# Unread products of constants put into four waits of TensorE

**Trace summary.** The page is one execution under the profiler, slowest core; times in us unless marked ns, Lnnn a source line. Parts: engine busy times, 40 slices in busy tenths (PEclk is TensorE's granted clock), DMA queues, the critical chain, the costliest instruction groups (busy, mean ns, idle before and its releaser), DMA issues.

```text
span 522.5 us, 9793 instructions; the slowest of 8 cores (503.2 to 522.5 us)
## 1 busy us (share of the span) xinstructions
PE 479.3 (92%) x3976; PEld 263.8 (50%) x3976; DVE 355.5 (68%) x534; ACT 311.4 (60%) x451; POOL 160.9 (31%) x128
## 2 busy tenths in 40 slices
PE   0799959889999999999999799779999999999996
PEld 0333444455656656565656478434444444444444
DVE  1588688888787868687989549896666544443224
ACT  2569768765867867677878684664343434333232
POOL 0000063342241515051424231034454544343212
PEclk9889978878888888889999899689999999999999
DMA  7999944001405032141211242013111111111111
GB/s 213 325 338 333 310 43 102 9 1 21 145 3 164 3 86 80 37 130 27 59 29 50 93 151 82 1 32 93 47 61 40 62 41 61 40 42 60 41 61 60
DMA packets 22844, 46.74 MB, mean 89 GB/s; under 512 B 8768, under 2 KB 11328, under 8 KB 21776
## 3 DMA queue, kind: packets, MB, share of 16 engines
q1 hardware_dynamic: 22800, 46.13, 28.6%
HBM read 34.93 MB, written 8.42 MB: 83 GB/s over the span
## 4 chain that ended last, share of the span: by engine, by line
PE 78%; DVE 13%; ACT 3%; DMA 3%; issue 2%; SPq 0%; DVEq 0%; ACTq 0%
PE ps L831 31%; PE ps L610 9%; PE ps L639 6%; PE ps L679 4%; PE ps L680 4%; PE ps L561 3%; PE ps L566 3%; PE ps L703 3%; PE ps L711 3%; PE ps L705 3%; PE ps L684 2%; DMA xT<-x 2%; DVE area L1243 2%; PE ps L643 2%; PE ps L534 2%
## 5 line engine op out<-in xcount | busy, mean ns | idle before, releaser
L831 PE MATMUL ps<-area,WH 128*128 128x512 f16 (+1 forms) x528 | 153.8, 374 | 0.2 <-DVE area L1364 0.2
L1027 POOL TENSOR_TENSOR area<-area 128x1024 f16<-128x1024 f32 x24 | 51.7, 2153 | 153.7 <-ACT area L952 153.7
L831 PE MATMUL ps<-area,WL 128*128 128x512 f16 (+1 forms) x264 | 98.7, 374 | 0.0
L1226 DVE TENSOR_REDUCE mxp<-ps 128x1 f32<-128x512 f32 x128 | 82.1, 682 | 14.2 <-PE ps L643 12.4
L952 ACT ACTIVATE area<-area 128x1024 f16<-128x1024 f32 x64 | 67.6, 1057 | 26.5 <-PE ps L711 24.9
L831 PEld LDWEIGHTS ps<-area,WH 128*128 128x128 f16 x528 | 51.7, 98 | 55.4 <-issue 1.6
L944 ACT ACTIVATE area<-ps 128x512 f32<-128x512 f32 x128 | 70.5, 589 | 13.1 <-PE ps L684 6.2
L1243 DVE TENSOR_TENSOR area<-area 128x1024 f16<-128x1024 f32 x40 | 53.7, 1343 | 18.5 <-ACT area L952 16.9
L1084 POOL TENSOR_TENSOR yT<-xrT,xT 128x512 f32<-128x512 f32 (+1 forms) x32 | 40.0, 1250 | 80.9 <-DVE xrT L1380 80.9
L1378 DVE TENSOR_TENSOR xrT<-area,yT 128x512 f32<-128x512 f32 (+1 forms) x33 | 34.2, 1035 | 39.8 <-ACT yT L1001 38.4
L679 PE MATMUL ps<-area 112*128 112x512 f16 x128 | 53.9, 421 | 3.4 <-DMA area<-max_row 3.3
(11 more groups left out here) (168 smaller groups left out, 765.8 us busy)
## 6 DMA issues: line engine op xcount, KB each, us to landing
xT<-x SPq DMA_DIRECT2D x16, 1024.0 KB, 15.3
xT<-x_own SPq DMA_DIRECT2D x8, 1024.0 KB, 7.7
out<-yT SPq DMA_DIRECT2D x31, 256.0 KB, 2.4
xT<-W SPq DMA_DIRECT2D x8, 512.0 KB, 5.0
WL<-w_qk SPq DMA_DIRECT2D x1, 1792.0 KB, 22.0
area<-bias_vectors SPq DMA_DIRECT2D x16, 96.0 KB, 3.1
area<-area SPq DMA_DIRECT2D x24, 64.0 KB, 2.1
area<-bias_vectors SPq DMA_DIRECT2D x16, 48.0 KB, 6.6
```

What stands on the lines that cost most here:

```text
L831: mm = pe.matmul(bank(n % 4)[:, 0:z - a], wp[:, k, e * P:(e + 1) * P], gp[s][:, k, a:z], start=(k == 0 and l == 0), stop=(k == TB - 1 and ...
L1027: nc.gpsimd.tensor_tensor(Plo[j % 2], P32[j % 2], Phi[j % 2], ALU.subtract).then_inc(lo_pool, 1)
L1226: nc.vector.tensor_reduce(mxp[:, i, half:half + 1], MB, AX.X, ALU.max).then_inc(m_free, 1)
```

**Timings so far.**

| what | value |
|---|---|
| time, median of 3 runs | 523.91 us (522.53 to 524.43) |
| the profiled execution: its time, span of its slowest core (core 5) | 524.28 us, 522.5 us |
| spans of cores 0 to 7 | 503.2, 506.7, 504.4, 505.2, 520.2, 522.5, 503.8, 504.3 us |
| mean granted TensorE clock, core 0 and core 5 | 0.966, 0.910 |
| TensorE busy on core 5 | 479.3 us (92% of the span) |
| granted clock, core 5, 120 to 200 us | 0.81 |
| granted clock, core 5, 72 to 76 us, 296 to 298 us, 330 to 340 us, 344 to 346 us | 0.50 in each |
| from the first transpose behind the last head to the first product of the gate | core 0: 311.37 to 324.91 us, core 5: 330.90 to 344.65 us |

**Task.**

```python
def _gn(v, G=32, eps=1e-5):             # one mean and variance for each batch and group of 32 channels
    g = v.reshape(B_, H_, W_, G, C_ // G)
    m = jnp.mean(g, axis=(1, 2, 4), keepdims=True)
    s = jnp.var(g, axis=(1, 2, 4), keepdims=True)
    return ((g - m) / jnp.sqrt(s + eps)).reshape(v.shape)

# layer 0, on _gn(x): attention over T = 1024 with 8 heads of 64
xi = jnp.einsum('bcft,hc->bhft', x, w_in)
...
qk = jnp.einsum('bct,dc->bdt', xr, w_qk)
sim = (jnp.einsum('bhnd,bhmd->bhnm', q, k) + bias) * scale
out = jnp.einsum('bhnm,bhmd->bhnd', softmax(sim), v)
out = jnp.einsum('bhft,ch->bcft', out, w_out)
x = x + out
# layer 1, on _gn(x): a gate over the channels
gate = sigmoid(jnp.einsum('bcnd,ed->bcne', coeffs, W) + b)
gated = coeffs * gate
x = x + where(abs(gated) < threshold, 0.0, gated)
```

**Modification.** Four groups of products of the identity with the first 384 float32 columns of a constant tile are added: 6 behind the first meeting of the engines, 5 ahead of the first score of the last head, 2 ahead of the first transposes behind the last head, and 1 ahead of the product that sums the second statistics. They write PSUM banks whose contents are overwritten before they are read. In the last head the wait for the bank is done first.

```diff
+            def idle_products(to, count):
+
+                for _ in range(count):
+                    pe.matmul(to[:, 0:3 * P], ident, pack32[:, 0:3 * P], start=True, stop=True)
+
...
             mm.then_inc(gm_rdy, 1)
             end_phase(pe, 1)
+            idle_products(bank(0), 6)
...
                 if j == 0:
                     pe.wait_ge(d_ld[s], cur // 2 * 32 + 32)
                     pe.wait_ge(qk_lo, cur * 2 + 2)
+                if j == 0 and cur == NH - 1:
+                    wait_turn(pe, prev, cur, 0)
+                    idle_products(turn_bank(0), 5)
...
                 for part in range(2):
                     pv(NH - 1, j, part)
 
+            idle_products(bank(1), 2)
             pe.wait_ge(o_done, 2 * NH)
...
+            idle_products(bank(5), 1)
             pe.wait_ge(mom_rdy, 2)
             pe.matmul(bank(7)[:, 0:2 * TB], gavg, mom[:, :, :].rearrange("p a k -> p (a k)"),
                       start=True, stop=True).then_inc(gm_rdy, 1)
```

**Forecast.** TensorE was taken to bound core 5, the slowest, through heads and gate, VectorE around both statistics. Terms of +0.8, -1.6 and -0.1 us summed to -0.9 us, giving 523.0 us, range 519.5 to 525.8.

**Outcome.** Run time went down by 3.2%.

| what | before | after |
|---|---|---|
| time, median of 6 runs each | 523.93 us (521.98 to 534.30) | 507.24 us (506.12 to 572.87) |
| ratio after to before | | 0.968 (95% interval 0.965 to 0.971) |
| profiled execution: time, span of its slowest core | 524.28 us, 522.5 us | 506.46 us, 504.7 us |

One execution of after took 572.87 us, with mean clocks of 0.81 to 0.83 on the four cores of one die; in it cores 4 and 5 also took 519.5 and 518.0 us at a mean clock of 0.93. Such outliers came with the kernel before too (534.30 and, in later rounds, 561.89 us), and the ratio leaves them out.

A forecast was written before the change was run, and what follows sets the result against it.

The forecast's parts named there:

- The long stretch at 0.81: Core 5's long stretch at that granted clock: might be granted more, worth far more than all terms; no term in the sum.
- First place: Six products behind the first meeting: the clock mostly fallen as they start, overrun by several us, partly absorbed: +0.8 us.
- The price of a product: Cost of one added product, two records of 384 columns: 0.64 us at full clock, twice that at half clock.
- Last head, −1.6 us: Five products, 3.2 us, fit the 3.30 us wait; the clock should hold and half of 3.3 us comes back.
- behind it, −0.1 us: Behind the last head: two products, 1.3 us, fit into 1.52 us; faster transposes gain little, as VectorE supplies the moments.
- The fall of the clock at the start of the gate: The fall around 344 us follows later waits and stays.
- The way to slower: Six products wholly at half clock, 7.7 us, transposes behind them, clock under 0.81 afterwards: 527 us; chance of slower 0.11.

**Why the forecast of 523.0 us was wrong.**

The main cause of the 16.7 us is the first of the four places. With the six products behind the first meeting alone the kernel took 510.8 us against 525.5 (ratio 0.971); with the three other places alone 523.4 (0.996); with six products of 8 columns in place of 384 at that first place 524.2 (0.998), so six instructions with hardly any work do nothing. Before, the TensorE clock of one to four pairs of cores went to 0.81 at 82 to 84 us and had that level for 160 us, through most of the eight heads; with TensorE at work in the wait ahead of the first transposes it did not in the profiled execution, nor, by the mean clocks, in four more of the six. The kernel before is the same test from the other side: the one execution in which no core had the low mean clock took 508.1 us. On core 5 the way from the first projection to the first product of the gate went from 266.2 us (78.45 to 344.65) to 245.5 us (78.10 to 323.57), and from there to the end it is 178 us in both kernels. That agrees with the products done: at 0.81 core 5 got through 935 of them from 112 to 200 us and at 1.00 through 1,042, 11% more time for the same work, which is some 16 us of the 160; of the other 4 us the later places gave 2.4. The time is that of the slowest core, so it fell to what the spared cores took all along.

Point by point:

- **The long stretch at 0.81 taken as given.** This is the step that failed. The forecast said that the products "can only bring back time lost where the granted clock stands at 0.50 behind a wait"; what they brought back was time lost at 0.81, some 16 of the 16.7 us. It saw the stretch on core 5, which set the time, and said that it "may be granted more, which would be worth far more than all the terms", but gave it no term in the sum and no reason for leaving it out. The trace of before had the order of events: clock at 0.50 on all eight cores between 69 and 79 us, back to full between 76 and 79 us, dense projections from 77.7 to 79.5 us, and 0.81 at 82.5 us on cores 4 and 5, less than 5 us behind. In the later rounds 31 of 32 executions of the kernel before had at least one such pair; a state that regular is a part of the kernel.
- **First place: the products overrun, +0.8 us.** The forecast put 1.4 us of the 3.97 us wait ahead of the meeting of the engines; it was 2.5 us (the six start 2.49 us after the last small sum), so only some 1.5 us were left to fill. It had the clock fall mostly ahead of them. It held on five of eight cores, where the six took 4.1 us and the first projection did not start later (78.10 against 78.45 us on core 5). There the term came out as a gain of 0.35 us. On cores 0 and 6 it fell for 6.5 us, the six took 6.9 to 7.2 us, and core 0, the slowest of after, began the projections at 80.29 us against 77.69. The price of a product, forecast as 0.64 us at full clock, was 0.66 (3.94 us from the first of the six to the first transpose on core 5). The size was good, though the rows that it names give more: 16 records, four abreast, in 1.93 us are 0.36 us for a record of 384 columns, where the forecast took 0.32.
- **Last head, −1.6 us, and behind it, −0.1 us.** The first held: after has no 0.50 at this place on any core, and from the first score of the last head to the first transpose behind it core 5 took 35.3 us before and 33.8 after, core 0 36.1 and 33.8, so 1.5 and 2.2 us. The second was too small on core 5: from the first transpose to the gate 13.75 and 12.82 us, so 0.9 us, on core 0 13.54 and 13.35. Together they gave 2.4 us on either core for 1.7. The three later places alone gave 0.4%, some 2 us. The wait behind the last head is VectorE's: with transposes of 1.97 us in place of 3.67 the small product waits 0.92 us for the moments. The fall of the clock at the start of the gate stayed, as forecast.
- **The way to slower,** 527 us with the six products at half clock ahead of the transposes and a clock under 0.81 afterwards: nearly all of the six ran at half clock on two cores, but the clock behind them was 1.00.

What was tried on the mechanism behind the 0.81: four products ahead of the meeting, which hold nothing back, gave 509.8 us (before 523.2), so neither a later start of the projections nor a delay of the cores is needed. Six products behind the transposes, with the low stretch as before on all cores, gave 511.8 us, and a mere wait of 2.6 to 3.1 us at that place 512.5 us, so the low stretch alone does not do it either. What the profiled executions of the three kernels with the loss have in common is that each of the eight cores comes back from 0.50 and starts the dense float16 work 0.7 to 3.3 us later; take away the return on half of the cores or more, or put the dense work off by 2 to 4 us, and the stretch is gone. That this coincidence counts is an inference, and the traces show that it is not enough. At the start of the gate in the kernel after, all eight cores come back from 0.50 between 326.8 and 329.4 us with the gate's float16 products already running, and the clock stays at 1.00; with the six products behind the transposes all eight come back at 103.4 to 106.5 us within the heads, and again no 0.81 follows.

One thing that differs is the loads: in the kernel before the DMA share was 0.66 to 1.01 over the cores at 78 to 80 us, in after at 326 to 330 us it was 0 to 0.21. The loads alone do not do it, since after has them at 78 to 80 us as well (0.59 to 1.00) and no 0.81. Whether return, dense work and loads have to come together was not tried. It was not shown either how many cores it takes, nor why the wait alone helps, as it let the clock fall again on five cores. What sets off the 0.81 stays open; that the first place prevents it (in nine of eleven executions, the other two being the outliers of 573 us), and that this is the gain, is shown.

The Trainium skill, "TensorE: Matmul & The Clock Gate", Part 1, tells of a peak-current limiter that takes a die to 13/16 of the clock within about 5 to 20 us of a third core starting dense matmuls there. The level agrees with the 0.81 of the traces, and the delay roughly, at its lower end: from a core's first projection to its fall to 0.81 it was 3.7 to 5.1 us, on the fourteen cores of three profiled executions that had it. It also says that the limiter "holds it while the load lasts"; here it let go after some 160 us while TensorE was still 100% busy (40.00 of the 40 us to 240 us on core 5), and the later dense stretch of 178 us ran at 1.00. It speaks of the whole die; in the profiled execution of before two cores of a die had the level and the other two did not. In both the measurement decides here.

**What to carry to other kernels.**

Compare the granted clock of all cores over time, not only the slowest core's busy time: when some cores run a long stretch at an odd level and others do not, look at what TensorE did on all of them in the 10 us ahead of its start. A wait of TensorE of 4 us just ahead of dense work went with a loss of some 16 us here, far more than its own length and the half-clock stretch behind it, and unread products in that wait, or a short delay of the dense work, are cheap things to try. Size such fillers to end with the wait, and put them where they start before the clock has fallen: four ahead of the meeting took 13.4 us off (523.2 to 509.8), six behind it 14.7 (525.5 to 510.8).

**What the runs showed of the hardware that was not expected.**

- The granted clock has a level of 0.81 that comes in an event: it began at 82 to 84 us and ended at 242 to 245 us on every core that had it in three profiled executions, with 0.50 for some 3.5 us in between on twelve of the fourteen cores, and it came in pairs of cores (0 and 1, 2 and 3, 4 and 5, 6 and 7), in any number of pairs from one to four.
- It ended with TensorE still 100% busy, and it did not come with every long load: the gate's 178 us, with TensorE close to 100% busy on all eight cores, ran at 1.00 but for the first microseconds at 0.50.
- How many pairs it took varied from one chip to another (by the mean clocks one pair in six of seven executions on one, mostly three or four on another), while the time of the slowest core hardly moved, in nearly all of them 522 to 527 us.
- At equal code the clock fell in the same wait of TensorE on some cores and not on others of one execution: with the six products, for 0, 3.5 or 6.5 us.
